# Small split weights in f16, and a new list for the beginning of a two-layer kernel

**Profile.** One profiled execution on the slowest core, in us unless ns is written; L12 is line 12 of the kernel. 1 busy time (PEld: TensorE's weight loads), 2 busy tenths in 40 slices (PEclk: granted clock), 3 DMA queues, 4 the chain that ended last, 5 costly groups with the idle time before them and its releaser, 6 DMA issues.

```text
span 285.9 us, 4670 instructions
## 1 busy us (share of the span) xinstructions
PE 272.6 (95%) x1676; PEld 172.3 (60%) x1676; DVE 182.4 (64%) x299; ACT 126.8 (44%) x218; POOL 157.4 (55%) x185
## 2 busy tenths in 40 slices
PE   7768899979999999999999999999999999999995
PEld 3665555545455555555554555566688888788783
DVE  4698498575748798676869446999775632433303
ACT  2522765645645162666666573041275530355500
POOL 3887768939477202335575566513387690167640
PEclk9997799999999999999999999999999999999999
DMA  7899681950000013010101101400200001200004
GB/s 268 281 214 266 91 132 19 207 110 0 0 2 24 13 39 110 2 37 14 39 25 42 37 1 39 110 0 2 72 3 0 1 2 73 76 0 0 0 0 147
DMA packets 12037, 17.86 MB, mean 62 GB/s; under 512 B 880, under 2 KB 6768, under 8 KB 12016
## 3 DMA queue, kind: packets, MB, share of 16 engines
q1 hardware_dynamic: 6624, 12.23, 13.0%
q0 software_dynamic: 4960, 4.98, 11.2%
q10 hardware_dynamic: 432, 0.38, 0.4%
HBM read 20.46 MB, written 2.10 MB: 79 GB/s over the span
## 4 chain that ended last, share of the span: by engine, by line
PE 85%; POOL 7%; DVE 3%; issue 2%; ACT 1%; DMA 1%; DVEq 0%; POOLq 0%; ACTq 0%
PE bank L736 17%; PE bank L623 15%; PE bank L624 15%; PE bank L591 9%; PE bank L593 9%; PE bank L592 9%; PE bank L664 3%; PE bank L585 2%; PE bank L695 2%; PE bank L684 1%; PE bank L685 1%; DVE X L1145 1%; POOL root L1170 1%; DMA X<-in_x 1%; POOL prod L1207 1%
## 5 line engine op out<-in xcount | busy, mean ns | idle before, releaser
L1262 POOL TENSOR_TENSOR hidl<-hid,hidh 128x512 f16<-128x512 f32 x28 | 32.3, 1155 | 38.4 <-ACT hidh L802 38.3
L623 PE MATMUL bank<-xh,gatew 128*128 128x512 f16 (+1 forms) x136 | 44.5, 346 | 0.3 <-DVE xl L973 0.3
L624 PE MATMUL bank<-xl,gatew 128*128 128x512 f16 (+1 forms) x136 | 44.4, 345 | 0.0
L1268 POOL TENSOR_TENSOR actl<-hid,acth 128x512 fp32r<-128x512 f32 (+1 forms) x22 | 28.6, 1309 | 28.5 <-ACT acth L809 28.4
L623 PE MATMUL bank<-xh,upw 128*128 128x512 f16 (+1 forms) x136 | 43.9, 342 | 0.0
L624 PE MATMUL bank<-xl,upw 128*128 128x512 f16 (+1 forms) x136 | 43.8, 341 | 0.0
L736 PE MATMUL bank<-downw,hidh 128*128 128x512 f16 x112 | 42.5, 379 | 0.0
L736 PE MATMUL bank<-downw,hidl 128*128 128x512 f16 x112 | 42.4, 379 | 0.0
L1170 POOL TENSOR_TENSOR root<-var,powers 128x4 f32<-128x4 f32 (+1 forms) x25 | 23.9, 960 | 28.2 <-DVE var L1020 22.8
L886 ACT ACTIVATE silu<-bank,early 128x512 f32<-128x512 f32 x28 | 19.3, 690 | 27.5 <-PE bank L624 27.5
L1102 DVE SCALAR_TENSOR_TENSOR hid<-bank,early,silu 128x512 f32<-128x512 f32 x28 | 21.0, 751 | 13.9 <-PE bank L624 13.3
(11 more groups left out here) (180 smaller groups left out, 600.5 us busy)
## 6 DMA issues: line engine op xcount, KB each, us to landing
X<-in_x SPq DMA_DIRECT2D x7, 256.0 KB, 7.2
downw<-in_down POOLq DMA_DIRECT2D x2, 896.0 KB, 10.8
out_x<-X SPq DMA_DIRECT2D x7, 256.0 KB, 2.0
stage<-in_v SPq DMA_DIRECT2D x6, 256.0 KB, 2.8
stage<-in_mask SPq DMA_DIRECT2D x4, 256.0 KB, 6.7
gatew<-in_gate POOLq DMA_DIRECT2D x1, 1024.0 KB, 10.5
upw<-in_up POOLq DMA_DIRECT2D x1, 1024.0 KB, 8.9
stage<-in_weight SPq DMA_DIRECT2D x4, 256.0 KB, 2.8
```

The costliest lines, as they stand in the source:

```text
L623: pe.matmul(bank_of(key)[:, c], w, xh[b][:, k, c], start=(k == 0), stop=False)
L624: mm = pe.matmul(bank_of(key)[:, c], w, xl[b][:, k, c], start=False, stop=(k == KT - 1))
L1262: pool.tensor_tensor(hidl[:, n % FT, :], hid[:, n % UNITS, :], hidh[:, n % FT, :], ALU.subtract).then_inc(hid_lo, 1)
L1268: pool.tensor_tensor(actl[0:K, n % UNITS, :], hid[0:K, n % UNITS, :], acth[0:K, n % UNITS, :].bitcast(F32), ALU.subtract).then_inc(hid_lo, 1)
```

**Timings so far.**

- time, median of 3 runs: 287.97 us (286.55 to 288.26)
- profiled execution: 288.34 us, span 285.9 us, mean granted clock 0.988
- TensorE busy: 272.6 us (95%)
- VectorE busy: 182.4 us (64%)
- GpSimd busy: 157.4 us (55%)
- ScalarE busy: 126.8 us (44%)
- chain of waits: TensorE 85%, GpSimd 7%, VectorE 3%
- DMA moved: 17.86 MB

**Task.**

```python
xn = layernorm(x)                                   # layer 0
# branch A: a small state-space network, width 64, depth 4
h = xn @ Win.T + bin
for l in range(4):
    y = sconv(silu(layernorm(h) * ln1_w + ln1_b))   # a scan over 256 positions
    h = h + y * sc_lin
    y = silu((layernorm(h) * ln2_w + ln2_b) @ W1.T + b1)   # 64 -> 256
    h = h + y @ W2.T + b2
a = (layernorm(h) * lnl_w + lnl_b) @ Wout.T + bout  # 64 -> 512
# branch B: ternary codes, inner width 1792
b = (silu(xn @ gate_w.T) * (xn @ up_w.T)) @ down_w.T
x = x + a + b
xn = layernorm(x)                                   # layer 1
x = x + (xn @ (w * blockmask).T + bias) \
      + low_rank_gated(xn, U1, V1, U2, V2, b1, b2)  # rank 128, inner width 1376
```

**Change tried.** F16 weight pairs, single steps and other places.

W1, Wout and the norm outputs `xs` that they multiply are kept in f16 in place of 32-bit. The high part of a weight is 64 times its value rounded to f16 (by ScalarE, before by VectorE), the low part is what remains (by VectorE, before by GpSimd). What reads the products scales by 1/64. `xs0` and `xs1` now lie together where the rank-128 product `ph` lies later.

The prologue becomes a flat list of single steps: the "root" follows its "stats" at a distance, "xl" (VectorE's low part of a transposed tile) is a step apart from "xt" (the transpose and ScalarE's high part), five filling products stand at one place, and the norm of tile 3 is done by ScalarE with an offset from VectorE. The steps that make the rows and centre Win move from the prologue to places behind dense step 0. All tables of places have other numbers; the first chain job of block 0 (the Win product) goes from 1.2 to 4.4, that of block 1 from 11.3 to 16.3.

```diff
-    place(XT_AT, [[("xt", 1, t)] for t in range(TPB)])
-    place(PREP_AT, [[("rowparts",)], [("winparts",)]])
+    place(XT_AT, [[("xt", 1, t), ("xl", 1, t)] for t in range(TPB)])
+    place(PREP_AT, [[("rows",)], [("rowparts",)], [("centre", "win")], [("winparts",)]])
...
-PROLOGUE = ((("stats", 0), ("stats", 1), ("load", 0), ("norm", 0), ("seed", 0), ("stats", 2), ("norm", 1), ("seed", 1)),
-            (("xt", 0), ("codes", 0), ("norm", 2), ("seed", 2), ("stats", 3), ("grow", 0)),
-            (("xt", 1), ("codes", 1), ("first", 0, 0), ("norm", 3), ("load", 1), ("grow", 1)),
-            (("xt", 2), ("rows", 0), ("first", 0, 1), ("first", 1, 0), ("grow", 2), ("grow", 3)),
-            (("xt", 3), ("centre", 0), ("first", 1, 1), ("first", 2, 0), ("first", 2, 1), ("first", 3, 0), ("first", 3, 1)))
+PROLOGUE = (("xt", 0), ("load", 1), ("seed", 0), ("stats", 0), ("root", 0), ("load", 0), ("stats", 1), ("stats", 2),
+            ("fill", 5), ("root", 1), ("codes", "up", 1), ("norm", 0), ("root", 2), ("norm", 1), ("seed", 1),
+            ("stats", 3), ("codes", "gate", 1), ("codes", "gate", 0), ("root", 3), ("xl", 0), ("norm", 2), ("xt", 1),
+            ("first", 0, 1), ("offset", 3), ("norm", 3), ("xt", 2), ("xt", 3), ("first", 1, 1), ("first", 2, 1),
+            ("first", 0, 0), ("first", 1, 0), ("seed", 2), ("xl", 1), ("grow", 0), ("codes", "up", 0), ("grow", 1),
+            ("grow", 2), ("first", 3, 1), ("xl", 2), ("first", 2, 0), ("first", 3, 0), ("xl", 3), ("grow", 3))
+ACT_NORMS = (3,)
...
-LOAD_AT = (0.1, 3.4, 10.5, 10.3)
-GROW_AT = (0, 0, 0, 0.4, 0.8, 0.8)
-LN_AT = (0, 0.8, 0.8, 0.8, 0.8, 2, 2.4, 6.4, 7)
-TABLE_AT = (3.8, 6.3, 6.3, 11.7)
-XT_AT = (5.3, 6, 9, 9.3)
-PREP_AT = (0, 0)
+LOAD_AT = (0, 0, 0, 5.9)
+GROW_AT = (0, 0, 0, 1.5, 1.5, 1.5)
+LN_AT = (1.9, 2.8, 3.3, 4.2, 6.4, 10.4, 10.8, 12.3, 13)
+TABLE_AT = (7.6, 14.9, 24.8, 52.7)
+XT_AT = (12.1, 12.4, 13.8, 14.7)
+PREP_AT = (0.2, 0.6, 0.8, 0.8)
...
-        W1h, W1l = sb("W1h", [P, DEPTH * DFF], F32R), sb("W1l", [P, DEPTH * DFF], F32R)
-        Wouth, Woutl = sb("Wouth", [P, D], F32R), sb("Woutl", [P, D], F32R)
+        W1h, W1l = sb("W1h", [P, DEPTH * DFF], F16), sb("W1l", [P, DEPTH * DFF], F16)
+        Wouth, Woutl = sb("Wouth", [P, D], F16), sb("Woutl", [P, D], F16)
...
-        xs = [sb(f"xs{b}", [P, BT], F32R)[:] for b in range(NBLK)]
+        r6 = overlay([(f"xs{b}", BT, F16) for b in range(NBLK)], [("ph", BT, F32R)])
+        xs = [r6[f"xs{b}"][:] for b in range(NBLK)]
...
+                if kind == "norm" and step[1:3] == (0, 0) and step[3] in ACT_NORMS:
+                    t = step[3]
+                    act.wait_ge(offset_ready, ACT_NORMS.index(t) + 1)
+                    act.activation(XN[:, t, :], X[:, t, :], ACT.Identity, bias=nmr[:, 1, t:t + 1],
+                                   scale=root[NBLK][:, t:t + 1]).then_inc(first_act, 1)
...
+                elif kind == "cast" and step[1:] in small:
+                    landed(act, step[1:])
+                    c0, c1 = chunk_range(*step[1:])
+                    act.activation(split[step[1]][0][:, c0:c1], stage[:, slot(step[1:]), :].bitcast(F32),
+                                   ACT.Copy, scale=float(HSCALE)).then_inc(small_hi, 1)
...
+                elif kind == "cast" and step[1:] in small:
+                    n = small.index(step[1:])
+                    c0, c1 = chunk_range(*step[1:])
+                    hi, lo = split[step[1]]
+                    dve.wait_ge(small_hi, n + 1)
+                    emit(dve.scalar_tensor_tensor(out=lo[:, c0:c1], in0=stage[:, slot(step[1:]), :].bitcast(F32),
+                                                  scalar=float(HSCALE), in1=hi[:, c0:c1], op0=ALU.mult,
+                                                  op1=ALU.subtract), small_lo)
```

More of the change, by code:

```diff
@@ L164, in build_order @@
     order = []
[L165 to L169, removed]
+    for kind, *at in PROLOGUE:
+        order += {"stats": [("stats", 0, 0, *at)], "root": [("root", 0, 0, *at, 1)], "norm": [("norm", 0, 0, *at)],
+                  "xt": [("xt", 0, *at)], "xl": [("xl", 0, *at)], "codes": [("cast", *at)]}.get(kind, [(kind, *at)])
     order.append(("decay",))
@@ L175, in build_order @@
     return order
-PROLOGUE = ((("stats", 0), ("stats", 1), ("load", 0), ("norm", 0), ("seed", 0), ("stats", 2), ("norm", 1), ("seed", 1)),
-            (("xt", 0), ("codes", 0), ("norm", 2), ("seed", 2), ("stats", 3), ("grow", 0)),
-            (("xt", 1), ("codes", 1), ("first", 0, 0), ("norm", 3), ("load", 1), ("grow", 1)),
-            (("xt", 2), ("rows", 0), ("first", 0, 1), ("first", 1, 0), ("grow", 2), ("grow", 3)),
-            (("xt", 3), ("centre", 0), ("first", 1, 1), ("first", 2, 0), ("first", 2, 1), ("first", 3, 0), ("first", 3, 1)))
+PROLOGUE = (("xt", 0), ("load", 1), ("seed", 0), ("stats", 0), ("root", 0), ("load", 0), ("stats", 1), ("stats", 2),
[5 more added lines that the diff above has]
+ACT_NORMS = (3,)
+FIRST_DVE = TPB - len(ACT_NORMS)
 WORK = {"gate": 4096, "up": 4096, "first": 2048, "down": 1792, "xt": 1024, "yt": 1024, "t1": 1024, "t3": 1024,
@@ L188 @@
 WARM = 15
-FILL = 3
 ROOTN = 16
@@ new lines @@
+PREP_AT = (0.2, 0.6, 0.8, 0.8)
+W1_AT = (15.2, 28.4)
+W2_AT = (16.3,)
+WOUT_AT = (23.9,)
+XBIAS_AT = (18, 43.6)
+MASK_AT = (40.7, 45.2, 58, 60.7, 76.7)
+U1_CAST_AT = (26.3,)
+V1_AT = (46.7, 58.5, 61, 63.8, 66.5, 72.9)
+U2_AT = (71, 71, 74.7)
+CHAIN_AT = ((4.4, 7.4, 9.2, 9.2, 11.1, 11.7, 12.8, 13.6, 15.9, 16.2, 17.4, 18.8, 20, 22.4, 24.9, 24.9, 24.9, 27.2, 29.5, 31.5, 33, 34.5, 35.3, 35.5, 37.2, 40, 41.4, 42.6, 42.9, 42.9, 44.7, 45.9, 47, 47, 49.5, 49.8, 52.1, 53.1, 55.3, 55.3, 57.2, 57.4, 58.8, 60.2, 61.2, 61.2, 64.7, 65.1, 68.3, 68.3, 72.2, 73.7, 74.8, 74.8), (16.3, 18.4, 19.7, 20.6, 20.8, 21.2, 24.8, 26.5, 29.2, 29.3, 31.6, 32.7, 33.4, 34.7, 35.3, 37, 37.5, 38.4, 40, 40.8, 42.8, 42.8, 44.1, 44.1, 46, 48.8, 49.2, 49.7, 50.2, 50.4, 52.1, 53.4, 55.5, 55.7, 58.6, 58.6, 60.4, 62.8, 63, 64.5, 65.6, 65.6, 68.4, 70.6, 72.9, 73.8, 76.6, 76.8, 78, 79.6, 81, 81.6, 84.7, 84.7))
@@ L218, in place_psum @@
+WMASK_AT = (73.4, 87.3, 87.3, 87.9)
+W_AT = (83.9, 91.8, 92.2, 94.3)
+LN1_AT = ((75.1, 77.7, 77.7, 78.2, 78.7, 80.8, 81.6, 81.6, 81.6, 82.6, 82.6, 82.8, 82.8), (86.7, 95.6, 96.7, 100.9, 101, 101.9, 101.9, 101.9, 103.2, 103.3, 104.8, 104.8, 105.1))
+YBIAS_AT = ((102, 108.4, 108.8, 108.8), (111.6, 118.7, 120.2, 123.2))
+V2_AT = (96.7,)
 def place_psum(order):
@@ L229, in free_at @@
                 "w1": ("wlow", b, *rest[:1]), "attn": ("out", b, *rest[:1]),
-                "down": ("down", b, *rest[:1], DPIECES - 1), "hgate": ("hidden", b, *rest[:1]),
+                "down": ("down", b, *rest[:1], DPIECES - 1), "hgate": ("hidden", b, *rest[:1]), "xt": ("xl", b, *rest[:1]),
                 "hup": ("hidden", b, *rest[:1])}.get(kind, key)
@@ L277, in two_layers @@
                for e in ("act", "dve")}
-    general = [c for c in casts if c[0] in ("U1", "V1", "U2", "w", "V2", "W1", "Wout")]
+    general = [c for c in casts if c[0] in ("U1", "V1", "U2", "w", "V2")]
+    small = [c for c in casts if c[0] in ("W1", "Wout")]
     source = {"gate": gate, "up": up, "down": down, "mask": mask, "w": weight}
@@ L378, in two_layers @@
                  "w": (r4["Wh"][:], r4["Wl"][:]), "W1": (W1h[:], W1l[:]), "Wout": (Wouth[:], Woutl[:])}
-        ph, pl = xs[0], plow[:]
+        ph, pl = r6["ph"][:], plow[:]
         zh, zl = (r3[n][:] for n in ("zh", "zl"))
@@ L409, in two_layers @@
         part_hi, part_lo = sem("part_hi"), sem("part_lo")
+        small_hi, small_lo = sem("small_hi"), sem("small_lo")
         masked = sem("masked")
@@ L433, in two_layers @@
         low_ready = [sem(f"low_ready{b}") for b in range(NBLK)]
+        first_act, offset_ready = sem("first_act"), sem("offset_ready")
         xn_act, nmr_ready, neg_ready = sem("xn_act"), sem("nmr_ready"), sem("neg_ready")
@@ L537, in load @@
                         sp.wait_ge(part_lo, general.index(before) + 1)
+                    elif before in small:
+                        sp.wait_ge(small_lo, small.index(before) + 1)
                     else:
@@ L638, in _ @@
                 if kind in ("xt", "yt"):
-                    if step[0:2] == ("xt", 1):
-                        transpose_tile(step, xn_act, step[2] + 1)
-                    else:
-                        layer = 0 if kind == "xt" else 1
-                        transpose_tile(step, xn_ready, (layer + step[1]) * TPB + step[2] + 1)
+                    _, b, t = step
+                    if kind == "yt":
+                        transpose_tile(step, xn_ready, FIRST_DVE + b * TPB + t + 1)
+                    elif b == 1:
+                        transpose_tile(step, xn_act, t + 1)
+                    elif t in ACT_NORMS:
+                        transpose_tile(step, first_act, ACT_NORMS.index(t) + 1)
+                    else:
+                        transpose_tile(step, xn_ready, t + 1)
+                elif kind == "fill":
+                    for _ in range(step[1]):
```

(53 more changed lines are left out.)

**Forecast.** TensorE was taken to bound the kernel, with savings at the beginning: 3 (waits) + 2.5 (clock) + 0.8 (f16) - 1 (early codes) = 5.3 us, from 287.97 to about 282.5 us, range 277.5 to 286.5 us.

**Outcome.** The kernel now needs 2.7% less time.

The kernel after takes 279.78 us (median of 4 runs, 279.11 to 279.94), the kernel before 287.9 us: a ratio of 0.9725, 95% interval 0.9694 to 0.9756. That is 8.1 us less. The profiled execution took 279.64 us, with a span of 276.9 us in place of 285.9. Executions of one kernel differ a little (20 of the kernel before had spans of 284.6 to 286.5 us, at a mean granted clock of 0.993 or 0.994 in 19 of them and of 0.988 in one, as in the profiled one), so the traces show where the time goes and the medians how much it is.

The account below looks back on a forecast made before the run.

Parts of the forecast that it names:

- the two waits: TensorE at the beginning: 2.5 us for Win's parts from VectorE, 2.0 us for the second block's ScalarE norm; about 3 us saved.
- The low clock: TensorE at 20 to 25 and 30 to 35 us, mean granted clock 0.66: about 2.5 us saved, from 1.7 us in each.
- moving the Win product and the transposes: Beginning: one more gate product ahead of Win's, seven more ahead of the second block's transposes; said to help remove the waits.
- The f16 products: TensorE: 0.235 us per 32-bit product against 0.21 to 0.22 in f16; 48 products save some 0.8 us.
- moving the splitting: Splitting of the f16 weights moved to ScalarE and VectorE: claimed off the path, with no term in the sum.
- all that lies behind 35 us: TensorE hardly stops from about 35 us on, so savings were said to count at the beginning; no term given.
- The early code load: Beginning: early transfers of codes compete with the first x tiles, put at 1 us lost.
- The strong rival: Up codes first, tables later: first norms 4 us later, TensorE waits mid-kernel, about 291 us; slower by over 1%: 0.07.
- The sum of 5.3 us: Whole kernel: 3 (waits) + 2.5 (clock) + 0.8 (f16) - 1 (early codes), from 287.97 to about 282.5 us.

**Why the prediction was right, and where it was not.**

I forecast 282.5 us (277.5 to 286.5) and faster; it was 279.78, 2.8% less than before.

**The main cause.** The beginning carries most of it: with the old beginning put back, and all else new, the kernel took 286.1 us, 6.3 us more than the kernel after. What held TensorE there was GpSimd's order. In the kernel before, the variances for the second block's norm were there at 24.5 us, but their inverse root came behind the table growth, at 27.5 us; ScalarE could norm only from 28.9 us, and TensorE, which takes its steps in order, stood at the second block's transposes until 29.84 us and ran at half clock from 31.17 to 34.55 us:

```profile
24.35 0.16 DVE L952 TENSOR_SCALAR var<-mv 128x4 f32<-128x4 f32 x1
...
27.46 1.05 POOL L1170 TENSOR_TENSOR root<-var,powers 128x4 f32<-128x4 f32 x1
...
28.65 0.20 POOL L1238 TENSOR_TENSOR nmr<-nmr,root 128x4 f32<-128x4 f32 x1
...
28.88 1.52 ACT L824 ACTIVATE XN<-X,nmr,root 128x512 f32<-128x512 f32 x2 [2.92 <-POOL nmr L1238]
29.84 0.63 PE L585 MATMUL bank<-early,XN 128*128 128x128 f32 x4 [1.97 <-ACT XN L824]
...
31.17 0.61 PE L623 MATMUL bank<-xh,gatew 128*128 128x512 f16 x1
...
34.55 0.41 PE L623 MATMUL bank<-xh,upw 128*128 128x512 f16 x1
```

Putting these norms, transposes and the Win products behind more gate and up products took 3.7 of the 6.3 us away (286.1 to 282.43 us). The other 2.6 us came with the new prologue and the places that go with it (loads, growth, statistics and Win's parts); there the chain's first root starts on GpSimd at 29.0 us instead of 32.0, and a TensorE wait of 2.3 us behind it is gone. This is not a quicker start: with the old prologue kept, TensorE began the first 512-column gate product 2.05 us sooner than in the kernel after. Which step of the new prologue gives how much was not separated, and the new prologue with the old places of the second block's norms was not run.

**Adding the two waits.** The place and the reason (norms held by GpSimd's table growth) were right; the sum over them was not. I took 3 us from a wait of 2.5 us (Win's parts) and one of 2.0 us (the second block's norm). They were no two terms: the second wait ended at a time that GpSimd set, so anything won ahead of it was lost in it. The run with the f16 pairs alone shows this: TensorE was 1.2 us ahead after the first wait, waited 3.3 in place of 2.0 us at the second, and started the next product at 30.31 us for 30.30. The right term was the lead that TensorE gets when the date of 29.84 us no longer binds it: by gate and up product no. 25 it was 7.1 us.

**The low clock.** I took 2.5 us from two stretches at 0.66. The one between 20 and 25 us cost nothing, since the wait behind it took up the loss: the profiled run with the f16 pairs alone did not have it and won nothing. Two such stretches were not the rule in the kernel before either: its mean granted clock was 0.988 in the profiled execution, and in 19 of 20 others 0.993 or 0.994, some half of that loss. The stretch after 30 us lies on the chain of waits: from 31.17 to 34.55 us TensorE took 3.4 us for work that takes half as long at full clock, 1.7 us. It is gone together with the wait ahead of it. That it cost 1.7 us of the end is not shown: no run kept that wait without the low clock. With the second block's norms later and the old prologue, two executions with a low stretch had spans of 280.0 and 280.2 us, and two without it 279.8 us; with the f16 pairs alone the three executions at 0.988 were among the longest, 287.9 to 289.2 us against 285.9 to 288.1 for the others.

**A change on TensorE alone.** I argued as if moving the Win product and the transposes did the work. Moved alone in the kernel before, they made it 9.6 us slower, 297.24 us: the chain's squares then stood on ScalarE behind the norms that wait for GpSimd. The places of the norms on ScalarE belong to the gain.

**The f16 products.** I took 0.8 us from the steps, and that was right: two steps take 0.44 us in place of 0.47, some 0.7 us over 48, and with the 32-bit form put back into the new list TensorE lost 0.9 us from its first W1 product to the end. That moving the splitting is off the path was wrong in both lists. Alone on the old list the f16 pairs made the kernel 0.4% slower (288.28 us for 287.62); in its trace VectorE waited 1.43 us for ScalarE's high part and the chain came 1.7 us late, which no run tested by itself. In the new list the 32-bit form was slower (281.52 us for 279.78): GpSimd was late with a low part and TensorE waited 1.26 us. What the f16 pairs are worth hangs on which engine is behind at that moment.

**What I left out.** A wait of 1.6 us near 62 us, for VectorE's low part in the chain, is gone after, and also with the old beginning put back and all else new. I had dismissed all that lies behind 35 us. That run, with the f16 pairs and the later places, is 0.5% under the kernel before.

**The early code load.** I put it at 1 us lost. With that load moved back the kernel took 278.53 us, 1.2 us less in the medians (the intervals of the two ratios overlap) and 0.6 us in the traces. The strong rival, first norms some 4 us later and a chain that makes TensorE wait in the middle, did not come: the first transpose starts 1.5 us later (7.93 for 6.45 us), and there is no wait behind 15 us.

The sum of 5.3 us, for 8.1 us measured, came out too small mainly at the step that added single waits instead of asking which date held the engine. That it came this near is partly luck: its terms for the waits and the clock, 5.5 us, stood for one lead of 7.1 us at 35 us, and the 1.6 us near 62 us were in no term.

**What to carry to other kernels.**

When several engines follow one list in order, waits that follow each other on the bottleneck engine are not added: look for the last one whose end another engine's date sets, and count how far the bottleneck engine could run ahead without it. Move the late step on the engine that makes it late together with its readers; a reader moved alone carries the lateness to the next step. Price a change of format at the engines that convert as well as at the products.

**What the runs showed of the hardware.**

A TensorE wait of the same length was not always followed by the low clock. With 2.5 us of waiting for Win's parts the mean granted clock between 20 and 25 us was 0.66 in the kernel before and 1.00 with the f16 pairs alone; when it fell after the wait that ended at 29.84 us, the half-rate steps began some 1.3 us later. The kernel before itself had a mean granted clock of 0.988 in one of 20 executions and of 0.993 or 0.994 in the others. The page "TensorE: Matmul & The Clock Gate" of the Trainium skill (part 1, section "What's actually happening") says that the chip's observation is not aligned with the kernel's start, so that such changes fall at different points; the spread between executions of one kernel agrees with that.

A VectorE operation took longer beside GpSimd. Centring W2, the same operation on the same shape, took 1.65 us in the kernel before, while GpSimd computed a low part and a root, and 0.69 us with the f16 pairs alone, where it ran while GpSimd ended a root and issued a load:

```profile
44.14 1.16 POOL L1262 TENSOR_TENSOR hidl<-hid,hidh 128x512 f16<-128x512 f32 x1 [2.51 <-ACT hidh L802]
44.19 1.65 DVE L931 SCALAR_TENSOR_TENSOR late<-late,wsum 128x512 f32<-128x512 f32 x1
```

```profile
46.61 0.69 DVE L952 SCALAR_TENSOR_TENSOR late<-late,wsum 128x512 f32<-128x512 f32 x1
46.72 2.06 POOL L1265 DMA_DIRECT2D downw<-in_down  x2
```

The page "SBUF — State Buffer" of the Trainium skill (section "SBUF: two separate sides") says that VectorE and GpSimd share a pair of ports, and that when a VectorE operation with two inputs in SBUF meets a GpSimd operation that reads SBUF, the one that starts first holds the pair for its whole instruction while the other stands still. Centring has two such inputs. The 0.96 us that were added here are near the 1.11 us that GpSimd's operation still ran, so the trace agrees roughly; no run tested it by itself.
